# x added in PSUM by TensorE, the second norm's statistics on ScalarE, five sums on VectorE

### Which function is being tuned?

```python
x = x + _L0_xattn_ref(ctx_2048, ctx_2048, _layernorm(x), L0_xattn_ssm_kernel, L0_xattn_D, 8)
x = x + _L0_ffn_ref(_layernorm(x), ...)
...
kv = jnp.einsum('bhil,bhjl->bijhl', k_, v_)      # 64 products i, j for each head
out = y + kv * D                                  # y: causal convolution of kv over l
out = jnp.einsum('bijhl,bhil->bjhl', out, q_)     # times q, summed over i
...
logits = xf @ gate_w.T
scores = jax.nn.softmax(logits, axis=-1)
gate_vals, idx = jax.lax.top_k(scores, TOPK)
```

### What does the change do?

In groups 0 to 2 TensorE now multiplies the identity by x into the bank and lays the transposes onto it as products that accumulate. ScalarE copies the sum out to X with a sum along the row, forms the mean, and squares the centred row with another sum; GpSimd scales that to a variance. The last group keeps the old way. The division of the gates by the softmax's sum goes from VectorE to ScalarE, ahead of the next tile's softmax. Of the sums over i that GpSimd had (4, 7, 10 and 10 in the four groups) it keeps 4, 6, 8 and 8.

```diff
 AHEAD = 2
 PR = 4
 POOL_SUMS_0 = (1, 4, 7, 10)
-POOL_SUMS_1 = (0, 2, 4, 6, 8, 10, 12)
-POOL_SUMS = (0, 1, 3, 4, 6, 7, 9, 10, 12, 13)
+POOL_SUMS_1 = (0, 2, 5, 8, 10, 13)
+POOL_SUMS = (0, 2, 4, 6, 8, 10, 12, 13)
 SUM_LAG = 6
 BLK = 8
 WR = 2 * BLK
...
             def scale2(g):
                 tiles = bass.ds(GB * g, GB)
+                if g < GROUPS - 1:
+                    pool.wait_ge(ln2_sq, GB * (g + 1))
+                    pool.tensor_scalar(ve2[:, tiles], sq2[:, tiles], inv_l, EPS, ALU.mult, ALU.add).then_inc(ln2_var, 1)
                 pool.wait_ge(ln2_var, g + 1)
                 pool.tensor_tensor(rs2[:, tiles], ve2[:, tiles], halfneg[:, tiles], ALU.pow).then_inc(ln2_rstd, 1)
                 pool.wait_ge(ln2_rstd, g + 1)
...
             def between(g, h):
-                if h == 5:
+                if h == 8:
                     scale2(g - 1)
             def group(g):
...
                 if pool_sums(n):
                     return
                 dve.wait_ge(y_used, n + 1)
-                if h == 0 and later(g):
+                if g > 0 and sums(n, False) == sums(H * g, False):
                     dve.wait_ge(o_tr, 2 * g)
                 dve.tensor_reduce(o[:, :, h * HD:(h + 1) * HD],
                                   prod[:, h % PR, :, :].rearrange("p a (j i) -> p a j i", i=HD),
...
                 for j in range(GB):
                     dve.wait_ge(x2_done, GB * g + j + 1)
-                    if later(g):
-                        dve.wait_ge(ln2_aggr, GB * g)
                     dve.sem_inc(held, 1)
                     dve.bn_stats(st2[:, j, :], X[:, GB * g + j, :]).then_inc(ln2_stat, 1)
                 for j in range(GB):
-                    dve.wait_ge(ln2_stat, GB * g + j + 1)
-                    if later(g):
-                        dve.wait_ge(ln2_var, g)
+                    dve.wait_ge(ln2_stat, j + 1)
                     dve.sem_inc(held, 1)
                     dve.bn_aggr(mv2[:, j, :], st2[:, j, :]).then_inc(ln2_aggr, 1)
-                dve.wait_ge(ln2_aggr, GB * g + GB)
+                dve.wait_ge(ln2_aggr, GB)
                 dve.tensor_scalar(nm2[:, bass.ds(GB * g, GB)], mv2[:, :, 0], -1.0, None, ALU.mult)
                 dve.tensor_scalar(ve2[:, bass.ds(GB * g, GB)], mv2[:, :, 1], EPS, None, ALU.add).then_inc(ln2_var, 1)
...
             def gates_of(t, j):
                 dve.wait_ge(ex_ready, t + 1)
-                dve.reciprocal(rsum[:, :], exsum[:, t % 2, :]).then_inc(rsum_ready, 1)
-                dve.wait_ge(rsum_ready, t + 1)
-                dve.tensor_scalar(rows[:, j, GATE:GATE + TOPK], ex6[:, t % 2, :], rsum[:, 0:1], None, ALU.mult
-                                  ).then_inc(gates_out, 1)
+                if later(t, 2):
+                    dve.wait_ge(gates_out, t - 1)
+                dve.reciprocal(rsum[:, t % 2:t % 2 + 1], exsum[:, t % 2, :]).then_inc(rsum_ready, 1)
             def choose(t, j):
...
                     at = tile_at(g, h, ticks)
                     if at and place == at_place:
                         step(*at)
-                if h == 3 and place == 0:
-                    x2(g - 1)
-                if h == 3 and place == 2:
-                    stats2(g - 1)
             def group(g):
...
                 act.wait_ge(xf_tr, t + 1)
                 act.activation(xfT(t), TRA[:, 0:L].rearrange("p (k c) -> p k c", c=P), ACT.Copy).then_inc(xfT_ready, 1)
+            def x2_stats(g):
+
+                for j in range(GB):
+                    t = GB * g + j
+                    act.wait_ge(o_tr, 2 * g + j // 2 + 1)
+                    act.activation(X[:, t, :], ATT[g][j // 2][:, (j % 2) * L:(j % 2 + 1) * L], ACT.Identity, scale=1.0,
+                                   accum_out=sum2[:, t:t + 1]).then_inc(x2_done, 1)
+                act.wait_ge(x2_done, GB * (g + 1))
+                act.activation(nm2[:, GB * g:GB * (g + 1)], sum2[:, GB * g:GB * (g + 1)], ACT.Copy, scale=-inv_l
+                               ).then_inc(ln2_mean, 1)
+                act.wait_ge(ln2_mean, g + 1)
+                for j in range(GB):
+                    t = GB * g + j
+                    if t > 0:
+                        act.wait_ge(ln2_sq, t)
+                    act.activation(squares[:, :], X[:, t, :], ACT.Square, bias=nm2[:, t:t + 1], scale=1.0,
+                                   accum_out=sq2[:, t:t + 1]).then_inc(ln2_sq, 1)
+
+            def gates(t):
+                act.wait_ge(rsum_ready, t + 1)
+                act.activation(rows[:, t % GB, GATE:GATE + TOPK], ex6[:, t % 2, :], ACT.Copy,
+                               scale=rsum[:, t % 2:t % 2 + 1]).then_inc(gates_out, 1)
+
             def softmax(t):
+                if t > 0:
+                    gates(t - 1)
                 act.wait_ge(index_done, t + 1)
                 act.activation(negm[:, :], top[:, t % 2, 0:1], ACT.Copy, scale=-1.0).then_inc(negm_ready, 1)
                 act.wait_ge(negm_ready, t + 1)
...
+            x2_stats(0)
             for u in range(LEFT + 2):
+                if u in (3, 7):
+                    x2_stats((u + 1) // GB)
                 if 0 < u <= LEFT:
                     softmax(u - 1)
                 norm2(u // GB, u % GB)
...
                     norm2((u + 3) // GB, (u + 3) % GB)
                 if u + 2 < B:
                     softmax(u + 2)
+                if u + 2 == B:
+                    gates(B - 1)
                 if u + 3 < B:
                     stage_xf(u + 3, u + 3)
                 if u + 4 < B:
...
                 else:
                     pe.wait_ge(x2_done, GB * g)
                 for j in range(GB):
+                    to = ATT[g][j // 2][:, (j % 2) * L:(j % 2 + 1) * L]
+                    if g < GROUPS - 1:
+                        pe.matmul(to, lhsT=ident[:, :], rhs=X[:, GB * g + j, :], start=True, stop=True)
                     for lb in range(LB):
-                        last = pe.transpose(ATT[g][j // 2][:, (j % 2) * L + lb * P:(j % 2) * L + (lb + 1) * P],
-                                            o[:, lb * GB + j, :], ident[:, :])
+                        if g < GROUPS - 1:
+                            last = pe.matmul(to[:, lb * P:(lb + 1) * P], lhsT=o[:, lb * GB + j, :], rhs=ident[:, :],
+                                             start=False, stop=True, skip_group_check=True)
+                        else:
+                            last = pe.transpose(to[:, lb * P:(lb + 1) * P], o[:, lb * GB + j, :], ident[:, :])
                     if j % 2:
                         last.then_inc(o_tr, 1)
```

More of the change, by code:

```diff
@@ L105, in build @@
         nmr1 = sb("nmr1", [P, B])
+        sum2 = sb("sum2", [P, B])
+        sq2 = sb("sq2", [P, B])
+        squares = sb("squares", [P, L])
+        inv_l = 1.0 / L
         st2 = sb("st2", [P, GB, 6])
@@ L119, in build @@
         exsum = sb("exsum", [P, 2, 1])
-        rsum = sb("rsum", [P, 1])
+        rsum = sb("rsum", [P, 2])
         onehot = sb("onehot", [P, 2, TOPK, E], F16)
@@ L192, in build @@
         ln1_scale, ln2_scale = sem("ln1_scale"), sem("ln2_scale")
+        ln2_mean, ln2_sq = sem("ln2_mean"), sem("ln2_squares")
         g_done, u_done, th_ready, g_emptied, g_out, u_out, half_done, hs_early, silu_ready, hs_ready, z_done, z_added = [sem(n) for n in (
```

### What does the profiler show before the change?

The page is one execution under the profiler, slowest core; times in us unless marked ns, Lnnn a source line. Parts: engine busy times, 40 slices in busy tenths (PEclk is TensorE's granted clock), DMA queues, the critical chain, the costliest instruction groups (busy, mean ns, idle before and its releaser), DMA issues.

```text
span 424.6 us, 6646 instructions
## 1 busy us (share of the span) xinstructions
PE 339.4 (80%) x1786; PEld 260.3 (61%) x1786; DVE 236.9 (56%) x816; ACT 123.9 (29%) x361; POOL 310.8 (73%) x397
## 2 busy tenths in 40 slices
PE   0969686687687599769999999999899899998100
PEld 0758586577586455347776767876566577876000
DVE  5998969988988856613334333344343334343044
ACT  1243022122223288712233332223323213232000
POOL 9799899799899136675877777778787778787500
PEclk9999989899969689969999999999999999999555
DMA  8999950000000000036999999999999986554669
GB/s 286 391 384 374 349 174 20 7 31 15 13 14 28 14 28 29 26 93 171 222 274 242 248 260 248 250 249 240 246 239 240 253 201 119 84 92 63 124 196 335
DMA packets 42323, 72.93 MB, mean 172 GB/s; under 512 B 4912, under 2 KB 31024, under 8 KB 42160
## 3 DMA queue, kind: packets, MB, share of 16 engines
q1 hardware_dynamic: 30000, 55.21, 38.2%
q0 software_dynamic: 12288, 17.31, 23.3%
HBM read 55.19 MB, written 17.31 MB: 171 GB/s over the span
## 4 chain that ended last, share of the span: by engine, by line
PE 54%; DMA 16%; POOL 14%; DVE 9%; issue 5%; SPq 1%; ACT 0%; DVEq 0%; POOLq 0%; ACTq 0%
PE bank L1173 14%; DMA routed_sum<-prod,slot_token 9%; PE bank L1062 9%; POOL kv L379 7%; PE bank L1192 5%; PE bank L1194 5%; PE bank L1080 5%; DMA qT<-token_rows,slot_token 4%; PE bank L984 3%; DVE prod L529 3%; PE bank L1158 3%; POOL prod L395 2%; PE bank L985 2%; PE bank L986 2%; DMA kT<-routed_sum 2%
## 5 line engine op out<-in xcount | busy, mean ns | idle before, releaser
L476 POOL DMA_INDIRECT routed_sum<-prod,slot_token x64 | 101.5, 1585 | 35.1 <-DVE prod L761 10.5
L1173 PE MATMUL bank<-w_sb,xn 128*128 128x352 f32 x256 | 87.9, 467 | 0.3 <-ACT xn L925 0.3
L463 POOL DMA_INDIRECT qT<-token_rows,slot_token x64 | 68.0, 1063 | 20.2 <-issue 13.4
L1173 PEld LDWEIGHTS bank<-w_sb,xn 128*128 128x128 f32 x256 | 49.4, 194 | 28.8 <-issue 13.2
L379 POOL TENSOR_TENSOR kv<-kT 128x256 f32<-128x256 f32 (+1 forms) x128 | 62.8, 521 | 3.0 <-PE bank L986 3.0
L750 DVE TENSOR_TENSOR he<-ge,bank 128x176 f32<-128x176 f32 x64 | 21.6, 338 | 76.2 <-ACT ge L933 76.2
L933 ACT ACTIVATE ge<-bank 128x176 f32<-128x176 f32 x64 | 20.4, 318 | 132.9 <-PE bank L1173 132.9
L984 PE MATMUL bank<-kv,T 128*128 128x192 f32 x128 | 37.6, 378 | 26.7 <-DVE prod L529 18.8
L761 DVE TENSOR_SCALAR prod<-bank,gate 128x256 f32<-128x256 f32 x64 | 31.0, 484 | 50.1 <-PE bank L1194 35.2
L529 DVE TENSOR_TENSOR prod<-bank,qT 128x128 f32<-128x128 f32 (+1 forms) x192 | 51.4, 323 | 5.2 <-PE bank L986 3.6
L1062 PE MATMUL bank<-kT,sw_sb 128*128 128x512 f32 (+1 forms) x96 | 49.4, 619 | 0.0
(11 more groups left out here) (110 smaller groups left out, 558.7 us busy)
## 6 DMA issues: line engine op xcount, KB each, us to landing
w_sb<-in_wa SPq DMA_DIRECT2D x64, 480.0 KB, 5.2
routed_sum<-blank SPq DMA_DIRECT2D x2, 2176.0 KB, 19.6
wb_sb<-in_wb SPq DMA_DIRECT2D x64, 48.0 KB, 5.0
token_rows<-rows SPq DMA_DIRECT2D x16, 136.0 KB, 1.7
T<-in_taps SPq DMA_DIRECT2D x4, 512.0 KB, 6.9
T<-routed_sum SPq DMA_DIRECT2D x4, 512.0 KB, 5.8
kT<-routed_sum SPq DMA_DIRECT2D x4, 512.0 KB, 5.6
out<-kT SPq DMA_DIRECT2D x4, 512.0 KB, 4.2
```

What stands on the lines that cost most here:

```text
L463: pool.indirect_dma_start(out=xe[:, s, :], out_offset=None, in_=xf_dram, in_offset=bass.IndirectOffsetOnAxis(ap=slot_token[:, e:e + 1], ax ...
L476: pool.indirect_dma_start(out=acc_dram[i], out_offset=bass.IndirectOffsetOnAxis(ap=slot_token[:, e:e + 1], axis=0), in_=ye[:, j % YE_R, :] ...
L1173: last = pe.matmul(HH[j % 2][:, 0:2 * FI], lhsT=xeT[:, j % 2, k, :], rhs=w_sb[:, r, k * 2 * FI:(k + 1) * 2 * FI], start=k == 0, stop=k == 1)
```

### What were the times without the change?

| | |
|---|---|
| time, median of 3 runs | 421.73 us (421.57 to 426.38) |
| the profiled execution | 426.67 us, span 424.6 us |
| busy over the span | PE 80%, PEld 61%, DVE 56%, ACT 29%, POOL 73% |
| busy in 80 to 100 us | PE 14.02, DVE 17.80, ACT 5.43, POOL 18.98 of 20.00 us |
| busy in 100 to 120 us | PE 14.54, DVE 18.39, ACT 4.35, POOL 18.11 of 20.00 us |
| busy in 140 to 160 us | PE 17.02, DVE 13.67, ACT 12.22, POOL 5.25 of 20.00 us |
| granted clock in 80 to 120 us | 0.91 and 0.92 of full speed |

### Did it help?

The kernel now needs 3.1% more time.

The changed kernel takes 437.4 us (median, 435.71 to 439.36), the kernel before beside it 424.06 us: a ratio of 1.0306, 95% interval 1.024 to 1.0373. It is slower by 3%.

A forecast was written before the change was run, and what follows sets the result against it. In groups 1 to 3 VectorE and GpSimd share the pace, TensorE waiting for either. Group 1 gains about 2 us, groups 2 and 3 each 2 to 3 less 1 to 2; about 4 us less, 417.5 us, range 410.5 to 424.0.

The forecast's parts named there:

- the longer transposes: Start of a group, TensorE: four products with x add as many columns as the eight transposes that take 1.04 us.
- a loss of 1 to 2 us a group: Groups 2 and 3: 1 to 2 us lost in each to VectorE's wait and the longer transposes together.
- the wait for ScalarE: Groups 2 and 3: VectorE waits some 5 us for the softmax, more than its removed adds and statistics took.
- ScalarE's block: Groups 2 and 3, ahead of a softmax and normalised tile: 8 passes of 0.59 us plus accumulator reads, about 7 us.
- The gain: Lighter GpSimd: group 1 gains about 2 us, groups 2 and 3 gain 2 to 3 us each before losses.
- The other side: Wait for ScalarE empties rings, TensorE's clock drops: 5 us more lost in groups 2 and 3 each, about 428; slower 0.08.

### Why was the prediction wrong?

The forecast was 417.5 us, some four less than before, with 424.0 as its upper end. The kernel took 437.4 us, 3.06% more than the one before. Two steps failed: the move of the scale was put at nothing, and the longer transposes were sized too small.

**The main cause.** Two details of the change cost 3.0% and 2.6%, each measured by undoing it alone, and outweigh the rest, which by itself saves 1.85%. The first is that GpSimd finishes the scale of the second norm three heads later in its list. With this put back alone the changed kernel took 426.77 us, the same as the kernel before (ratio 1.0003); moved alone in the kernel before, it cost 1.87%. The second is that a group's transposes take 3.5 us in place of 0.9. With these made short again alone, and x left out, the changed kernel took 427.23 us (ratio 1.005); lengthened alone in the kernel before, they cost 1.58%. With both undone, and x again left out, it took 417.96 us, 0.9815 of the kernel before. Both cost less when laid singly onto the kernel before than within the change; that difference is near the width of the intervals, and no run separates it.

**The late scale: a step that was missing.** The prediction priced the work that the change adds and takes away, and did not speak of the step that it moves. GpSimd's scale gains one instruction of 0.19 us and is otherwise the same work, and its data was ready: in group 2 the squares were done at 87.83 us and GpSimd came to the scale at 97.80 us. But TensorE has the first normalised tile of a group at a fixed place in its own list, and stood there for 3.94 us in group 1 and 2.62 us in each of groups 2 and 3. In all it waited 11.0 us for normalised tiles, and 1.8 us with the scale put back. The kernel before had about 1.4 us to spare at this point: the tile was ready at 57.10 us (begun at 56.50), and TensorE took it up at 58.54 without a wait. Three heads of GpSimd, about 2 us each (a group of 16 takes 30 to 34 us), are more than that. Behind the stand in group 2 TensorE had 0.50 of its clock for 4 us; how much of the 3.0% is the stand and how much the slower clock was not separated.

**The transposes: a term that was mis-sized.** The prediction had them grow by the four products with x, about 1.04 us, and charged them in groups 2 and 3 alone, within a loss of 1 to 2 us a group that was also to hold the wait for ScalarE, which it had put at some 5 us. The four products took 4 x 0.43 = 1.7 us. The eight transposes behind them were written as products that accumulate: sixteen instructions in place of eight a group, 0.22 us for a transpose where it was 0.11. Together it is 2.6 us more a group, ahead of each of groups 1 to 3, at a place for which GpSimd, VectorE and ScalarE all wait (16.7, 5.8 and 18.8 us in the changed kernel).

**The wait for ScalarE: feared, and small.** The prediction had ScalarE's block last 7 us and VectorE wait some 5 us for the softmax behind it. The passes out of the bank took 0.38 us and not 0.59, the squares 0.51 us, and the reads of the sums largely overlapped them, so with short transposes the block lasted 4.3 us, and VectorE waited 1.22 us. In the changed kernel the block lasted 5.4 us (82.46 to 87.83), in part because it waited 0.92 us for the second half of the transposes, and VectorE's wait was 1.74 us.

**The gain: about the right size, its source not shown.** The prediction counted on about 2 us in group 1 and on 2 to 3 us in each of groups 2 and 3 from the sums that leave GpSimd, 6 to 8 us in all before the losses. With the scale and the transposes undone the change was worth some 8 us (1.85%), with x left out. But moved alone in the kernel before, the same sums gave a ratio of 1.0000: TensorE's wait for GpSimd fell from 6.8 to 2.4 us and that for VectorE rose from 18.8 to 24.6 us. This fits the reading that neither engine alone set the pace. The gain needed the adds, statistics and gates off VectorE; whether it needed the move of the sums as well is open, as the former were not tried without it.

**The other side.** The strongest way to a slower kernel was given as 428 us, by a wait for ScalarE that drops the clock. The kernel was slower than that. The clock did drop (0.50 from 100 to 104 us, and 0.91 over group 2 against 1.00 with both details undone), but behind the stand for the late scale.

What stays open: the first 1.06 us, ahead of the first group's transposes, and the last 0.94 us, between the transposes of group 3 and the first gather. The shares of the four products with x and of the eight transposes in the cost of the long transposes were not tried apart.

### What carries over to other kernels?

Where every engine works a fixed list in order, look at each step that a change moves, also when it adds no work: find who takes its result at which place of its own list, and how many microseconds lie between in the trace. A stretch for which several engines wait at once, like these transposes, is to be costed at its length times its number of occurrences (here 3 times 2.6 us; lengthened alone, they cost 7 us), and the form of the instruction counts: a transpose written as a product that accumulates took 0.22 us where a plain one took 0.11. And where two engines share the pace, look at both before moving work from one to the other: here five sums, moved alone, changed nothing.

### What did the runs show of the hardware?

A transpose of 128x128 32-bit data took 0.11 us of TensorE's time in a row of eight (0.89 us), and 0.22 us as a product with the identity (four instructions for two transposes in 0.44 us). The Trainium skill, "TensorE: Matmul & The Clock Gate", section "Terms", gives the transpose mode as four times faster for FP32; in this kernel the plain transpose was twice as fast as the product, and the measurement decides.

ScalarE's pass over 128x256 32-bit values out of a PSUM bank, with a sum along the row, took 379 ns, the squaring pass out of SBUF 508 ns. The profile gives each read of the accumulator nearly 0.2 us, but a read begins before its pass ends: from one pass to the next it was 0.36 us for the copies (75.14, 75.51, 75.86 and 76.22 us, with both details undone) and 0.64 us for the squares (76.97, 77.61, 78.24 and 78.88 us). Two such passes a tile are so about 1.0 us; the estimate of 7 us a group had put 0.59 us for each pass, and the reads on top.
